# Gated graph steps: the first loads on two queues, and the first adjacency product tile by tile

## The diff under test

SyncE loads adj in four parts of 128 columns and no longer the first x; ScalarE loads the first x in two parts, before and after the load of its function table. On TensorE the first aggregate goes tile by tile, with the transposes of x in two parts and those of u3 between tiles 2 and 3; those of u5 come last, after a wait for u3's low part, whose bank they take. There are 7 warm-up products in place of 9. ScalarE and VectorE follow the new order. Left out below is one line, GpSimd's wait for the last part of adj.

```diff
@@ -67,7 +67,7 @@
     DT = D // P
     HALVES = 2
     EPS = 1e-5
-    WARM_UPS = 9
+    WARM_UPS = 7
     LAST_STEP = UNITS - SLOTS
     NORMALISED_IN = (1, 2)
     QUAD = 32
@@ -178,7 +178,7 @@
         chunk_bank = [v_bank, ra_bank]
         tile_bank = u_bank + z_bank
         PREP = [("adj", 0, 4), ("adj", 1, 5), ("adj", 2, 6), ("adj", 3, 7),
-                ("u3", 0, 4), ("w4", 0, 5), ("u5", 0, 2), ("w3", 0, 6), ("w5", 0, 7)]
+                ("u3", 0, 4), ("w4", 0, 5), ("w3", 0, 6), ("w5", 0, 7), ("u5", 0, 4)]
         SPLIT = {what: q + 1 for q, (what, i, bank) in enumerate(PREP)}
 
 
@@ -189,7 +189,8 @@
         nat_moved = [sem(f"nat_moved{s}") for s in range(SLOTS)]
         xT_moved = [sem(f"xT_moved{s}") for s in range(SLOTS)]
         y_stored = [sem(f"y_stored{s}") for s in range(SLOTS)]
-        adj_loaded = [sem(f"adj_loaded{j}") for j in range(HALVES)]
+        adj_loaded = [sem(f"adj_loaded{t}") for t in range(NT)]
+        first_rows_loaded = sem("first_rows_loaded")
         w_loaded = {w: sem(f"{w}_loaded") for w in WEIGHTS}
         bias_loaded = sem("bias_loaded")
 
@@ -313,10 +314,12 @@
 
 
             adj_rows = adj.rearrange("(t p) m -> p t m", p=P)
-            columns = N // HALVES
-            sp.dma_start(adj_in[:, :, 0:columns], adj_rows[:, :, 0:columns]).then_inc(adj_loaded[0], 16)
-            sp.dma_start(x_in[0][:, :, :], x_rows[0]).then_inc(x_loaded[0], 16)
-            sp.dma_start(adj_in[:, :, columns:N], adj_rows[:, :, columns:N]).then_inc(adj_loaded[1], 16)
+            def load_adj(t):
+                sp.dma_start(adj_in[:, :, t * P:(t + 1) * P], adj_rows[:, :, t * P:(t + 1) * P]
+                             ).then_inc(adj_loaded[t], 16)
+
+            for t in range(NT):
+                load_adj(t)
             for w, src in (("u3", u3_w), ("w4", w4_w), ("w3", w3_w), ("w5", w5_w), ("u5", u5_w)):
                 sp.dma_start(w_in[w][:, :, :], src.rearrange("(t p) i -> p t i", p=P)).then_inc(w_loaded[w], 16)
             sp.dma_start(x_in[1][:, :, :], x_rows[1]).then_inc(x_loaded[1], 16)
@@ -345,6 +348,8 @@
 
                         if not first:
                             sp.wait_ge(y_summed, summed(p - 1, 1, NT - 1))
+                        if first:
+                            sp.wait_ge(first_rows_loaded, 16)
                         for s in range(SLOTS):
                             sp.wait_ge(x_loaded[s], 16 * p + 16)
                             sp.dma_start(x_res[s][:, :, :], x_in[s][:, :, :]).then_inc(x_kept[s], 16)
@@ -500,14 +505,21 @@
                     nc.tensor.matmul(ra_bank[j][:, :], first_rows(nat_hi, t, j), adjT_hi[:, t, :],
                                      start=t == 0, stop=False)
 
-            def first_low(t, j):
+            def first_rows_low(t):
+
+                pe.wait_ge(nat_lo_ready, half(0, 0, t // (NT // HALVES)))
+                for j in range(HALVES):
+                    nc.tensor.matmul(ra_bank[j][:, :], first_rows(nat_lo, t, j), adjT_hi[:, t, :],
+                                     start=False, stop=False)
+
+            def first_adj_low(t):
 
                 pe.wait_ge(prep_lo, t + 1)
-                nc.tensor.matmul(ra_bank[j][:, :], first_rows(nat_hi, t, j), adjT_lo[:, t, :],
-                                 start=False, stop=False)
-                pe.wait_ge(nat_lo_ready, half(0, 0, t // (NT // HALVES)))
-                return nc.tensor.matmul(ra_bank[j][:, :], first_rows(nat_lo, t, j), adjT_hi[:, t, :],
-                                        start=False, stop=t == NT - 1)
+                for j in range(HALVES):
+                    done = nc.tensor.matmul(ra_bank[j][:, :], first_rows(nat_hi, t, j), adjT_lo[:, t, :],
+                                            start=False, stop=t == NT - 1)
+                    if t == NT - 1:
+                        done.then_inc(a_done, 1)
 
             def adjacency(p, k, j):
 
@@ -536,40 +548,51 @@
             for _ in range(WARM_UPS):
                 nc.tensor.matmul(v_bank[0][:, 0:P], warm[:, :], warm[:, :])
             pe.wait_ge(ident_ready, 1)
-            pe.wait_ge(adj_loaded[0], 16)
-            for q in range(NT // HALVES):
-                prepare(q)
-            pe.wait_ge(x_loaded[0], 16)
-            for j in range(HALVES):
-                for t in range(NT):
-                    done = nc.tensor.transpose(u_bank[j][:, t * P:(t + 1) * P],
-                                               x_in[0][:, t, j * P:(j + 1) * P], ident[:, :])
-                done.then_inc(x_transposed, 1)
-            for t in range(NT // HALVES):
-                first_high(t)
-            for j in range(HALVES):
-                first_low(0, j)
-            pe.wait_ge(adj_loaded[1], 16)
-            for q in range(NT // HALVES, NT):
-                prepare(q)
-            for j in range(HALVES):
-                first_low(1, j)
-            for t in range(NT // HALVES, NT):
-                first_high(t)
-            for j in range(HALVES):
-                for t in range(NT // HALVES, NT):
-                    done = first_low(t, j)
-                done.then_inc(a_done, 1)
-            for q in range(NT, len(PREP)):
-                w = PREP[q][0]
+            def first_transposed(tiles):
+
+                for j in range(HALVES):
+                    for t in tiles:
+                        done = nc.tensor.transpose(u_bank[j][:, t * P:(t + 1) * P],
+                                                   x_in[0][:, t, j * P:(j + 1) * P], ident[:, :])
+                    if tiles[-1] == NT - 1:
+                        done.then_inc(x_transposed, 1)
+
+            def prepare_adj(t):
+                pe.wait_ge(adj_loaded[t], 16)
+                prepare(t)
+
+            def prepare_weight(w):
                 if w in w_sum:
                     pe.wait_ge(w_added, 1 + list(w_sum).index(w))
                 else:
                     pe.wait_ge(w_loaded[w], 16)
-                if w == "u5":
-                    pe.wait_ge(a_lo_ready, half(0, 0, 0))
-                prepare(q)
+                prepare(SPLIT[w] - 1)
+
+            prepare_adj(0)
+            pe.wait_ge(first_rows_loaded, 16)
+            first_transposed(range(NT // HALVES))
+            prepare_adj(1)
+            first_high(0)
+            first_rows_low(0)
+            first_adj_low(0)
+            first_high(1)
+            prepare_adj(2)
+            pe.wait_ge(x_loaded[0], 16)
+            first_transposed(range(NT // HALVES, NT))
+            first_rows_low(1)
+            first_adj_low(1)
+            prepare_adj(3)
+            first_high(2)
+            first_rows_low(2)
+            first_adj_low(2)
+            prepare_weight("u3")
+            first_high(3)
+            first_rows_low(3)
+            first_adj_low(3)
+            for w in ("w4", "w3", "w5"):
+                prepare_weight(w)
             pe.wait_ge(prep_lo, SPLIT["u3"])
+            prepare_weight("u5")
 
             def pair(p, last):
                 for k in range(UNITS):
@@ -582,7 +605,7 @@
 
                     pe.wait_ge(a_lo_ready, half(p, k, 1))
                     if k == 0:
-                        pe.wait_ge(prep_lo, SPLIT["u5"])
+                        pe.wait_ge(prep_lo, SPLIT["w4"])
                     for j in range(HALVES):
                         weigh(ra_bank[j], "w4", j, aT_hi, aT_lo).then_inc(r_done, 1)
 
@@ -628,10 +651,10 @@
                 for j in range(HALVES):
                     state_hi(p, s, s, j)
 
-            def new_rows(p, s, halves=range(HALVES)):
+            def new_rows(p, s):
 
                 act.wait_ge(x_loaded[s], 16 * p + 16)
-                for j in halves:
+                for j in range(HALVES):
                     nc.scalar.copy(flat_half(nat_hi[s], j), flat_half(flat(x_in[s]), j)).then_inc(nat_hi_ready, 1)
 
             def a_high(p, k, j):
@@ -642,24 +665,39 @@
 
                 nc.scalar.activation(table_scratch[:, :], table_scratch[:, :], ACT.Sigmoid)
 
-            act.wait_ge(scratch_ready, 1)
-            load_table()
-            for q, (what, i, bank) in enumerate(PREP):
-                if q == 1:
-                    new_rows(0, 0, [0])
-                if q == NT // HALVES:
-                    new_rows(0, 0, [1])
-                    for j in range(HALVES):
-                        act.wait_ge(x_transposed, j + 1)
-                        nc.scalar.copy(hT_hi[0][:, j, :], u_bank[j][:, :]).then_inc(h_hi_ready, 1)
-                if what == "u3":
-                    for j in range(HALVES):
-                        nc.scalar.copy(hT[0][:, j, :], u_bank[j][:, :]).then_inc(first_hT_ready, 1)
-                    a_high(0, 0, 0)
-                    a_high(0, 0, 1)
+            def load_rows(tiles, loaded):
+                act.dma_start(x_in[0][:, tiles, :], x_rows[0][:, tiles, :]).then_inc(loaded, 16)
+
+            def prepare_high(q):
+                what, i, bank = PREP[q]
                 act.wait_ge(prep_done, q + 1)
```

(41 more changed lines are left out.)

## The program it belongs to

```python
def _L0_gnn_ref(x, in_mat, out_mat, w3_w, w3_b, u3_w, u3_b, w4_w, w4_b, w5_w, w5_b, u5_w, u5_b):
    def _lin(v, W, b):
        return jnp.einsum('...i,oi->...o', v, W) + b
    h = x
    for _ in range(3):
        a_in = jnp.einsum('nm,bmd->bnd', in_mat, h)
        a_out = jnp.einsum('nm,bmd->bnd', out_mat, h)
        av = jnp.concatenate([a_in, a_out], axis=-1)
        z = jax.nn.sigmoid(_lin(av, w3_w, w3_b) + _lin(h, u3_w, u3_b))
        r = jax.nn.sigmoid(_lin(av, w4_w, w4_b) + _lin(h, u3_w, u3_b))
        hv = jnp.tanh(_lin(av, w5_w, w5_b) + _lin(r * h, u5_w, u5_b))
        h = (1.0 - z) * h + z * hv
    return h
# x: (16, 512, 256), adj: (512, 512), w3/w4/w5: (256, 512), u3/u5: (256, 256), all float32
x = _layernorm(x + _L0_gnn_ref(x, adj, adj, ...), axis=-1)
```

## Where the time went without the edit

| | |
|---|---|
| time, median of 3 runs | 936.59 us (935.67 to 936.69) |
| the profiled execution's own time | 936.82 us |
| its span | 934.8 us |
| TensorE (PE) busy | 927.0 us, 99% |
| VectorE (DVE) busy | 810.6 us, 87% |
| ScalarE (ACT) busy | 472.2 us, 51% |
| start of u3's first product | 16.70 us |

### Profiler output for the unedited kernel

How to read it: one execution, slowest core, us unless ns; L and a number is a source line. 1 busy time by engine, 2 the same in 40 slices (tenths; PEclk the granted TensorE clock), 3 DMA queues, 4 the chain that set the end, 5 groups by cost and what they waited for, 6 DMA issues and landing times.

```text
span 934.8 us, 11773 instructions
## 1 busy us (share of the span) xinstructions
PE 927.0 (99%) x4138; PEld 770.3 (82%) x4138; DVE 810.6 (87%) x1368; ACT 472.2 (51%) x796; POOL 21.0 (2%) x29
## 2 busy tenths in 40 slices
PE   9999999999999999999999999999999999999997
PEld 8888888888888888888888888888888888888886
DVE  6888899888998789988899788988889888898896
ACT  5544555445544545455544554455544554455544
POOL 1000000000000000000000000000000000000000
PEclk9999999999999999999999999999999999999999
DMA  6321132222222232223212332134222431223212
GB/s 204 90 68 46 51 81 93 68 67 71 64 90 67 80 77 45 90 68 107 50 45 90 89 91 45 45 96 114 59 45 45 119 105 45 46 59 86 59 23 67
DMA packets 69280, 68.90 MB, mean 74 GB/s; under 512 B 5392, under 2 KB 64784, under 8 KB 69264
## 3 DMA queue, kind: packets, MB, share of 16 engines
q1 hardware_dynamic: 68672, 68.31, 26.8%
q10 hardware_dynamic: 432, 0.39, 0.1%
q0 software_dynamic: 160, 0.01, 0.0%
HBM read 19.40 MB, written 8.39 MB: 30 GB/s over the span
## 4 chain that ended last, share of the span: by engine, by line
PE 98%; issue 1%; DVE 1%; ACT 0%; POOL 0%; POOLq 0%; DVEq 0%; ACTq 0%
PE bank L431 32%; PE bank L430 32%; PE bank L432 32%; PE bank L531 1%; PE bank L537 0%; PE bank L500 0%; PE bank L509 0%; PE bank L506 0%; DVE stats L911 0%; POOL rstd L416 0%; POOLq L101 0%; PE bank L545 0%; ACT y L755 0%; DVE bank L1012 0%; DVE rh L1018 0%
## 5 line engine op out<-in xcount | busy, mean ns | idle before, releaser
L639 ACT CAST aT_hi<-bank 128x512 fp32r<-128x512 f32 x96 | 56.4, 588 | 197.6 <-PE bank L432 196.2
L430 PE MATMUL bank<-adjT_hi,nat_hi 128*128 128x512 f32 x376 | 146.3, 389 | 0.0
L431 PE MATMUL bank<-adjT_lo,nat_hi 128*128 128x512 f32 x376 | 146.3, 389 | 0.0
L432 PE MATMUL bank<-adjT_hi,nat_lo 128*128 128x512 f32 x376 | 146.3, 389 | 0.0
L1012 DVE TENSOR_TENSOR bank<-bank,u_sb 128x512 f32<-128x512 f32 x96 | 66.6, 699 | 78.1 <-PE bank L432 75.7
L671 ACT ACTIVATE v_sb<-bank,bias 128x512 f32<-128x512 f32 x94 | 64.7, 689 | 79.1 <-PE bank L432 79.1
L860 DVE STREAM_TRANSPOSE h_blocks<-hT 128x512 f32<-128x512 f32 x94 | 101.6, 1082 | 0.0
L707 ACT ACTIVATE r_sb<-bank,bias 128x512 f32<-128x512 f32 x96 | 65.7, 690 | 55.9 <-DVE bank L1012 55.9
L694 ACT COPY u_sb<-bank 128x512 f32<-128x512 f32 x96 | 56.2, 587 | 71.4 <-PE bank L432 71.4
L430 PEld LDWEIGHTS bank<-adjT_hi,nat_hi 128*128 128x128 f32 x376 | 70.6, 188 | 14.7
L432 PEld LDWEIGHTS bank<-adjT_hi,nat_lo 128*128 128x128 f32 x376 | 70.6, 188 | 14.6
(11 more groups left out here) (111 smaller groups left out, 1930.7 us busy)
## 6 DMA issues: line engine op xcount, KB each, us to landing
nat<-h_blocks SPq DMA_DIRECT2D x186, 128.0 KB, 2.6
x_in<-in_x_dram SPq DMA_DIRECT2D x16, 512.0 KB, 4.1
x_mixed<-in_x_dram SPq DMA_DIRECT2D x15, 512.0 KB, 3.9
hT<-x_blocks SPq DMA_DIRECT2D x60, 128.0 KB, 2.7
out_dram<-y SPq DMA_DIRECT2D x15, 512.0 KB, 4.9
x_res<-x_in SPq DMA_DIRECT2D x14, 512.0 KB, 3.8
adj_in<-in_adj_dram SPq DMA_DIRECT2D x2, 512.0 KB, 5.4
x_mixed<-x_blocks SPq DMA_DIRECT2D x8, 128.0 KB, 2.9
```

What stands on the lines that cost most here:

```text
L430: nc.tensor.matmul(out, w_hi, m_hi, start=first, stop=False)
L431: nc.tensor.matmul(out, w_hi, m_lo, start=False, stop=False)
L432: return nc.tensor.matmul(out, w_lo, m_hi, start=False, stop=last)
L639: nc.scalar.copy(aT_hi[:, j, :], ra_bank[j][:, :]).then_inc(a_hi_ready, 1)
```

## On the chip

Change in run time: +0.17%.

The changed kernel took 937.84 us (median of 16 runs, 937.14 to 940.46) against 936.54 us (16 runs of the kernel before, same chips): 1.30 us longer, a ratio of 1.0017 with a 95% interval of 1.001 to 1.0024. The time lies above the forecast range, which ended at 937.3 us.

What follows compares the result with a forecast made beforehand. TensorE was taken to bound the kernel, busy 99% of the span. Terms 13.7 + 0.6 + 0.7 + 0.7 + about 1.0 put u3's first product at 16.7 to 16.8 us, practically the old 16.70: 936.4 us, range 935.3 to 937.3.

Steps and rivals of the forecast that it cites:

- a tie: Whole kernel: time within 0.2% (1.87 us) of the kernel before, chance 0.93.
- the sign: Whole kernel, beyond a tie: faster given 0.04, slower 0.03.
- what hangs behind the first sums: Before u3's first product: a_high, a_low, w5's addition, w5's and u5's transposes follow half 0's sums, ending at 16.7 to 16.8 us.
- the first term: End of the first sums: half 0 done at 13.7 us, against about 13.5 us before.
- a gain if VectorE ran ahead: End of the stretch before u3's first product: if VectorE ran ahead, the head's 0.5 us would be gained.
- a hole that a new order could fill: TensorE before u5's transposes: 0.33 us of hole on record, the new order fills holes.
- The head: Warm-ups and first adj transposes: two warm-ups fewer save up to 0.9 us; with adj's smaller first part, 0.5 us won.
- the 4.4: Start of the kernel: the smaller first part of adj estimated to have landed at about 4.4 us.
- the slow side: Loads: slower 512-byte runs of adj and late second half of x block ScalarE, TensorE waits 1 us or so, 937.6 us.

## Review

### Why the prediction was wrong

The forecast was 936.4 us, 935.3 to 937.3, a tie by far the likeliest; measured were 937.84 against 936.54 us, a loss of 0.17%. The ratio is within the 0.2% of a tie, the sign and the range were missed.

**Main cause.** The new order hands the end of the start-up to VectorE. Before, TensorE's own list is, by the profile, the chain up to u3's first product, at 16.70 us. In the changed kernel w5's transposes, two steps from u3's product, wait for the last of eight VectorE operations in a row, 0.60 us apart, and u3's product starts at 18.00 us; from there both kernels run 918.1 us. Two things lengthen that queue's end. VectorE makes u3's low part ahead of w3's addition in place of behind w5's: one operation, 0.60 us. And the queue starts later: its first operation, the low part of the last adj tile, starts at 12.21 in place of 11.57 us. The two give 1.24 of the 1.30 us between the two profiles.

Three kernels show the first part. With VectorE's old order alone the changed kernel took 937.16 us; with w4's addition moved out of the queue into idle time, and nothing else, 937.17 us; with VectorE's order and the place of u5's transposes both as before, 937.09 us. Each is about 0.7 us less than the changed kernel, and than two others that left the queue alone and ran beside them (937.87 and 937.88 us). From that low part to u3's product they take 5.36, 5.21 and 5.12 us, against 5.79 us in the changed kernel and 5.13 us in the kernel before; the first gains least, since u5's transposes then wait for u3's low part.

The second part, the later start, is made of two things. The old order with the new loads alone took 936.67 us, 0.3 us more than the kernel before, and TensorE waits there for adj's second part. The other 0.4 us lies between that kernel and the new order with the old end (937.09 us). From the transposes of adj's second tile to the low part of the last one, 5.06 us pass in the old order with the new loads, and 5.35 to 5.40 us in four executions with the new order, with 7 and with 9 warm-ups alike: twelve products of 512 columns, 0.23 us each, now stand before the last tile's transposes in place of eight, while four of x's transposes (0.11 us each) have moved ahead of that stretch. That would make 0.3 us of the 0.4. The start also differs by some tenths between executions of one kernel, so these parts hold for the medians. In one execution of the changed kernel with 9 warm-ups, the shortest of 11, the queue started at 11.49 us, and it still took 937.70 us.

**The step that failed: what hangs behind the first sums.** The prediction had the sums of half 0 end at 13.7 us and added ScalarE's high part, VectorE's low part, w5's addition and 1.0 us of transposes, for 16.7 to 16.8 us. The sums ended at about 14.55 us, and ScalarE began the high part at 14.59, so the first term was 0.9 us short. But that chain doesn't bind either. The high part needs 0.59 us, and VectorE began the low part only at 15.82 us, 0.64 us after its end. The test was to finish half 0's sums first, as the kernel before does: ScalarE's copy began 0.47 us earlier, counted from the start of VectorE's queue, VectorE's low part still waited its turn, and the time stayed at 937.87 us. The prediction took from VectorE's list only what stands behind the low part, and left out what stands ahead of it: that VectorE executes in program order, that it is occupied from 12.21 us on, and that the diff put one operation more ahead of the two additions that TensorE waits for. It even forecast a gain if VectorE ran ahead; it was VectorE that ran behind.

The profile of the kernel before held the sign. Beside the rows above it has VectorE's addition of w3's halves and the transposes of w4 (from `rh`) and u5 (from `change`):

```profile
13.98 0.69 DVE L801 TENSOR_TENSOR rh<-v_sb 128x512 f32<-128x512 f32 x1
...
14.69 0.60 PE L531 MATMUL bank<-ident,rh 128*128 128x128 f32 x4
...
15.41 0.63 PE L531 MATMUL bank<-ident,change 128*128 128x128 f32 x4
```

ScalarE's high part ended at 14.13 us (13.54 + 0.59) and VectorE took it up at 14.58, 0.45 us later: VectorE was occupied then already. The low part ended at 15.26 us, w4's transposes at 15.29, and u5's, which need both, started at 15.41. So VectorE's queue had no slack at this wait even before, and whatever delays its start reaches u3's product. The prediction read the 0.33 us that the weight loads stood idle there as a hole that a new order could fill; TensorE's matmuls stood idle for 0.12 us, and what they wait for by the code is VectorE's low part.

**The head was overvalued.** The two warm-ups fewer and an adj part of half the size, landing at 4.4 us, were to win 0.5 us; the prediction named no row for the 4.4. The part of 256 KB landed 4.0 us after its issue, at about 4.75 us, and the first transposes' weight loads began at 4.85 in place of 4.94 us: 0.1 us. Before, the part of 512 KB had needed 4.1 us. In six other executions with these loads the first part took 3.8 to 4.5 us, and in three of the four with 7 warm-ups the first transposes started no earlier than before (5.07, 5.19 and 5.37 us against 5.07). "DMA: Bandwidth & Descriptors" in the Trainium skill, section "Issuing engines are not separate DMA queues", says that a second issuing engine saves only the issuing time; the old order with the new loads alone agrees, at 936.67 against 936.38 us.

**The mechanism named for the slow side was another one.** Slower loads of adj and a late second half of x, blocking ScalarE, were to cost 1 us or so. The loads do cost something, 0.3 us when they alone are changed, but not that way: ScalarE turned to x's second half at 7.98 us, right behind its operation before, and it was TensorE that waited, for adj's second part. From 4 to 8 us the transfer engines moved 315 GB/s in that kernel, against 343 GB/s before; whether the shorter runs of adj or the second queue make it was not separated.

**What held.** TensorE bounds all that follows, the loss is that of u3's start, and it is less than 0.2%. The two warm-ups fewer neither win nor lose anything in the median: with 9 of them in the changed kernel it was 937.88 us.

### What to carry to other kernels

Where several engines share a dense start-up, write down each engine's list in order with its durations, not only the dependences: an operation moved ahead of one that another engine waits for costs its full 0.6 us, once its own engine never idles from there to that one. When an operand was ready well before the engine took it up, that engine has no slack there. Look for the idle time ahead of such a queue and put there what is already loaded. Splitting a first load wins only what the landing of its first part wins, here 0.1 us for half the bytes, and the work may then wait for the second part.

### What the runs showed of the hardware that was not expected

TensorE runs the first transposes at half its rate for a time that differs from run to run, and the granted clock doesn't show it: it reads 1.00 in every stretch up to 12 us of all kernels looked at. In one execution of a kernel with 7 warm-ups the first four transposes took 0.63 us, in another 1.09 us, and in a third products of 512 columns still took 0.42 us each until 9.68 us, against 0.23 us later. Runs as long as that third one make a second cluster of times: with 7 warm-ups and the new order 18 of 60 runs had spans over 936.45 us, the rest up to 936.2 us; with 9 warm-ups none of 11 did, and none of the 65 runs with the old order and 9 warm-ups that ran beside these experiments. In that third execution TensorE idled for 0.77 us between the warm-ups and the first part of adj; but in another it idled for 0.94 us and ran its first four transposes in 0.63 us, so the length of the gap alone doesn't decide it. "TensorE: Matmul & The Clock Gate" in the Trainium skill, section "What's actually happening", says that how many matmuls run cold varies between runs of one kernel; these runs agree. That every run of the cluster is of this kind is inferred from this one trace. Why 9 warm-ups avoid it, the longer activity or the missing gap, was not separated.

VectorE's operations of 0.68 us on 512 columns start every 0.60 us in a row, so the queue's cost is counted by 0.60 and not by the duration shown.
